# Transposing the normalized tiles by DMA instead of on TensorE, with three double steps free of fill work ahead of FFN1

## The diff under test

The transposes on TensorE and their copies out of PSUM by VectorE go. In their place SyncE issues four transposing DMAs per block, SBUF to SBUF, which write h1T directly. VectorE normalizes the four tiles 2, 3, 10 and 13 double steps behind the output projection, and the DMAs are placed one step behind each, while FFN2's last group of the previous block fills TensorE. Tiles 2 and 3 wait for the DMAs that read tiles 0 and 1, as they share their buffers. The 16 units of transposes leave QUOTA: 3 steps in place of 1 have no fill work, FFN1 is spread over 50 steps of 4 in place of 48, and the large step beside the gelu has 56 matmuls in place of 64. GpSimd's residual of tiles 2 and 3 moves from steps 36 and 39 to 31 and 36.

```diff
-U_D, U_T, U_F1, U_F2, U_END = 64, 128, 144, 400, 592
-QUOTA = [4] * 36 + [0] + [4] * 48 + [64, 4, 4, 28] + [4] * 39
+U_D, U_F1, U_F2, U_END = 64, 128, 384, 576
+QUOTA = [4] * 32 + [0] * 3 + [4] * 50 + [56, 4, 4, 28] + [4] * 39
-NG = 52
-G_D, G_T, G_F1, G_F2 = 8, 10, 14, 46
+NG = 48
+G_D, G_F1, G_F2 = 8, 10, 42
 def split(J):
-    if J < 256 + START and U_D < CUM[l] <= U_T:
+    if J < 256 + START and U_D < CUM[l] <= U_F1:
         return False
-    return QUOTA[l] == 4 and not U_T < CUM[l] <= U_F1
+    return QUOTA[l] == 4
+        ld_t = [sem("ld_t0"), sem("ld_t1")]
 def pe_post
-            for tt in range(4):
-                gi = G_T + tt
-                ...
-                pe_bank(e, group(pq, gi))
-                e.wait_ge(dve_h1b, 4 * pq + tt + 1)
-                ...
-                for cc in range(8):
-                    m = e.transpose(tb[:, cc * 128:(cc + 1) * 128],
-                                    h1b_sb[tt % 2][:, cc * 128:(cc + 1) * 128], idb[:])
-                m.then_inc(pe_fill, 1)
...
                         if hc == 0:
-                            e.wait_ge(dve_fill, group(pq, G_F1))
+                            e.wait_ge(ld_t[0], 32 * (pq + 1))
+                            e.wait_ge(ld_t[1], 32 * (pq + 1))
 def act_post
-                while l < due(U_T) + 4:
+                while l < due(U_F1) + 4:
 def dve_apply
             if which == 0 and tt >= 2:
-                e.wait_ge(pe_fill, group(pq, G_T + tt - 2) + 1)
+                e.wait_ge(ld_t[tt % 2], 16 * (2 * pq + 1))
-        def dve_transposed(e, pq, tt):
-            ...
-            e.tensor_copy(bass.AP(h1T_sb, tt * 128, [[4096, 128], [512, 8], [1, 128]]),
-                          pf[gi % 2][:].bitcast(BF16).rearrange("p (c t) -> p c t", c=8),
-                          ).then_inc(dve_fill, 1)
 def dve_post
-            for tt in range(2):
-                while l < due(U_D) + 2 + tt:
+            for tt in range(4):
+                while l < due(U_D) + (2, 3, 10, 13)[tt]:
                     yield
                     l += 1
                 dve_apply(e, pq, 0, tt)
             if pq:
                 nst, l = yield from dve_f2(e, pq - 1, 3, nst, l)
-            for tt in range(4):
-                ...
-                dve_transposed(e, pq, tt)
-                if tt < 2:
-                    dve_apply(e, pq, 0, tt + 2)
 def sp_post
+            for tt in range(4):
+                while l < due(U_D) + (3, 4, 11, 14)[tt]:
+                    yield
+                    l += 1
+                e.wait_ge(dve_h1b, 4 * pq + tt + 1)
+                if pq and tt == 0:
+                    e.wait_ge(pe_fill, group(pq - 1, G_F1 + NHC - 1) + 1)
+                e.dma_start_transpose(bass.AP(h1T_sb, tt * 128, [[4096, 128], [512, 8], [1, 128]]),
+                                      h1b_sb[tt % 2][:]).then_inc(ld_t[tt % 2], 16)
 def gp_post
-                    if l == (19, 22, 36, 39)[tt]:
+                    if l == (19, 22, 31, 36)[tt]:
                         gp_residual(e, pq, tt)
```

More of the change, by code:

```diff
@@ L117, in fill_bank @@
         return (u // 8) % 2
-    if u < U_T:
+    if u < U_F1:
         return F2_SEQ[u - U_D][0]
@@ L514, in pe_post @@
                 k = yield from pe_f2(e, pq - 1, 3, which, k)
-            for tt in range(4):
-                gi = G_T + tt
[L517 to L521, removed]
-                pe_bank(e, group(pq, gi))
-                e.wait_ge(dve_h1b, 4 * pq + tt + 1)
-                if pq == 0 and tt == 0:
-                    e.wait_ge(ld_id, 16)
-                tb = pf[gi % 2][:].bitcast(BF16)
-                for cc in range(8):
-                    m = e.transpose(tb[:, cc * 128:(cc + 1) * 128],
-                                    h1b_sb[tt % 2][:, cc * 128:(cc + 1) * 128], idb[:])
-                m.then_inc(pe_fill, 1)
             for hc in range(NHC):
@@ L815, in dve_apply @@
                             ALU.subtract, ALU.mult).then_inc(signal, 1)
-        def dve_transposed(e, pq, tt):
-            gi = G_T + tt
-            e.wait_ge(pe_fill, group(pq, gi) + 1)
-            e.tensor_copy(bass.AP(h1T_sb, tt * 128, [[4096, 128], [512, 8], [1, 128]]),
-                          pf[gi % 2][:].bitcast(BF16).rearrange("p (c t) -> p c t", c=8),
-                          ).then_inc(dve_fill, 1)
         def dve_f2(e, pq, q4, nst, l):
@@ L874, in dve_post @@
                 nst, l = yield from dve_f2(e, pq - 1, 3, nst, l)
-            for tt in range(4):
-                while l < due(U_T + 4 * tt + 4):
-                    yield
-                    l += 1
-                dve_transposed(e, pq, tt)
-                if tt < 2:
-                    dve_apply(e, pq, 0, tt + 2)
             for hc in range(NHC):
```

## What the kernel has to compute

```python
q, k, v = split_heads(x @ Wq + bq), split_heads(x @ Wk + bk), split_heads(x @ Wv + bv)
pattern = einsum('bhid,bhjd->bhij', k, q) / sqrt(64)
prob = softmax(pattern, axis=-2)                 # over the keys
out = einsum('bhis,bhid->bhsd', prob, v)
x = layernorm(x + concat(out) @ Wo + bo)
h = gelu(x @ w1 + b1)                            # exact gelu
x = layernorm(x + h @ w2 + b2)
```

## Where the time went without the edit

| | before |
|---|---|
| Time, median of 3 runs | 2865.84 us (2861.24 to 3074.87) |
| Profiled execution, own time | 2868.86 us |
| Its span, slowest core | 2867.3 us |
| Busy: PE, ACT, DVE, POOL | 2777.6, 2307.8, 1049.0, 717.0 us |
| Chain that ended last | PE 86%, issue 4%, DVE 4%, DMA 3%, ACT 2% |
| HBM traffic | 453.60 MB read, 61.87 MB written |
| Granted TensorE clock | 0.994 to 0.997 of full speed |

### Its profile

The page is one execution under the profiler, slowest core; times in us unless marked ns, Lnnn a source line. Parts: engine busy times, 40 slices in busy tenths (PEclk is TensorE's granted clock), DMA queues, the critical chain, the costliest instruction groups (busy, mean ns, idle before and its releaser), DMA issues.

```text
span 2867.3 us, 54685 instructions; the slowest of 8 cores (2848.4 to 2867.3 us)
## 1 busy us (share of the span) xinstructions
PE 2777.6 (97%) x21664; PEld 1124.9 (39%) x21664; DVE 1049.0 (37%) x1340; ACT 2307.8 (80%) x2237; POOL 717.0 (25%) x917
## 2 busy tenths in 40 slices
PE   6999999999998999999999999999999999999988
PEld 2444333333343334343443344433433343434343
DVE  3423333243333433443234333442244334432442
ACT  3322999999998999999999999999999999999410
POOL 0000000222232312251234123322333122512454
PEclk9999999999999999999999999999999999999999
DMA  9726998424463446444564457344634464445457
GB/s 286 258 96 149 158 164 155 140 100 137 148 222 125 166 145 208 181 168 142 164 210 140 155 189 238 137 144 136 230 137 166 151 221 163 166 134 167 139 168 239
DMA packets 119211, 483.35 MB, mean 169 GB/s; under 512 B 18096, under 2 KB 37680, under 8 KB 99120
## 3 DMA queue, kind: packets, MB, share of 16 engines
q0 software_dynamic: 67600, 240.21, 29.5%
q1 hardware_dynamic: 51360, 239.64, 24.2%
HBM read 453.60 MB, written 61.87 MB: 180 GB/s over the span
## 4 chain that ended last, share of the span: by engine, by line
PE 86%; issue 4%; DVE 4%; DMA 3%; ACT 2%; SPq 1%; POOL 0%; DVEq 0%; ACTq 0%; POOLq 0%
PE ps_od L429 35%; PE pf L369 16%; PE ps_s L400 15%; PE pf L368 10%; PE ps_od L427 3%; PE ps_s L299 3%; PE pf L316 2%; ACT es_sb L642 2%; PE ps_od L316 1%; DMA w_sb<-w_scr 1%; DMA h_sb<-x 1%; DVE dd_sb L786 1%; SPq L933 1%; DMA xst<-xt 1%; DMA xst<-wv 0%
## 5 line engine op out<-in xcount | busy, mean ns | idle before, releaser
L642 ACT ACTIVATE es_sb<-ps_s 128x1024 bf16<-128x1024 f32 x2048 | 2076.7, 1023 | 207.6 <-PE ps_s L400 95.5
L429 PE MATMUL ps_od<-es_sb,v_sb 64*128 64x512 bf16 x7008 | 1804.6, 378 | 0.0
L429 PEld LDWEIGHTS ps_od<-es_sb,v_sb 64*128 64x128 bf16 x7008 | 595.4, 94 | 652.4 <-PE ps_od L429 281.7
L400 PE MATMUL ps_s<-q_sb,k_sb 64*128 64x512 bf16 x4096 | 782.2, 378 | 31.3 <-ACT es_sb L642 11.8
L1068 POOL DMA_DIRECT2D w_sb<-w_scr x768 | 418.9, 547 | 1497.3 <-PE pf L369 1153.9
L369 PE MATMUL pf<-w_sb,hT_sb 64*128 64x512 bf16 x2824 | 725.0, 377 | 0.0
L369 PE MATMUL pf<-h1T_sb,w_sb 64*128 64x512 bf16 x2520 | 649.7, 378 | 0.0
L888 DVE TENSOR_SCALAR hT_sb<-pf,b_pp 128x512 bf16<-128x512 f32 x256 | 190.2, 743 | 522.1 <-PE pf L369 422.3
L400 PEld LDWEIGHTS ps_s<-q_sb,k_sb 64*128 64x128 bf16 x4096 | 200.7, 94 | 361.5 <-issue 109.5
L369 PEld LDWEIGHTS pf<-w_sb,hT_sb 64*128 64x128 bf16 x2824 | 261.9, 94 | 142.3 <-issue 1.0
L776 DVE COPY raw_sb<-ps_od 128x512 f32<-128x512 f32 x64 | 44.3, 692 | 726.5 <-PE ps_od L427 726.5
(11 more groups left out here) (72 smaller groups left out, 1554.0 us busy)
## 6 DMA issues: line engine op xcount, KB each, us to landing
w_sb<-w_scr POOLq DMA_DIRECT2D x768, 256.0 KB, 4.2
v_sb<-v_scr SPq DMA_DIRECT2D x64, 1536.0 KB, 7.7
k_sb<-k_scr SPq DMA_DIRECT2D x56, 1024.0 KB, 10.9
xst<-xt SPq DMA_DIRECT2D x16, 1024.0 KB, 12.9
w_scr<-w POOLq DMA_DIRECT2D x32, 512.0 KB, 11.8
h_sb<-x SPq DMA_DIRECT2D x32, 512.0 KB, 15.2
y<-h_sb SPq DMA_DIRECT2D x32, 512.0 KB, 10.3
v_scr<-vst POOLq DMA_DIRECT2D x8, 1536.0 KB, 7.2
```

The costliest lines, as they stand in the source:

```text
L400: m = e.matmul(ps_s[g % 2][:, hh * 512:(hh + 1) * 512], k_sb[p % 2][hh * 64:(hh + 1) * 64, kc * 128:(kc + 1) * 128], q_sb[hh * 64:(hh + 1) ...
L429: m = e.matmul(ps_od[hh][:], vals, probs, start=(kc == 0 and part == "lo"), stop=(kc == 31 and part == "hi"), tile_position=(r.start, 0))
L642: e.activation(es_sb[g % NES][:], ps_s[g % 2][:], AF.Exp, scale=SCALE,).wait_op(pe_s, g + 1, "sem-ge").then_inc(act_exp, 1)
```

## On the chip

New time over old: 1.0106, so slower.

| | before | after |
|---|---|---|
| Time, median | 2866.43 us | 2899.57 us |
| Ratio to before | | 1.0106, 95% interval 1.009 to 1.0123 |
| Profiled execution, own time | 2868.86 us | 2899.42 us |
| Its span, slowest core | 2867.3 us | 2897.8 us |
| Busy PE, ACT, DVE | 2777.6, 2307.8, 1049.0 us | 2769.2, 2310.4, 1036.3 us |

The kernel became 1% slower, some 30 us; 2863 us, and no more than 2896, had been forecast. TensorE is busy 8 us less and yet the span is 30 us longer. In some executions of any of these kernels the cores of one die run at a lower clock and take longer; ratios compare executions without that.

A forecast was written before the change was run, and what follows sets the result against it. TensorE was taken to bound the steady part, ScalarE's exponentials just fitting inside. From 2866 us, 10 us gained inside attention and 7 us lost waiting for transposes gave about 2863 us, range 2848 to 2896 us.

The forecast's parts named there:

- "Some 10 us" gained inside attention: Seven blocks inside attention: 1.5 us gained in each, 0.6 us from the empty steps and 0.9 us from the burst.
- the 0.9 of 1.75 us: Burst beside the gelu, 56 matmuls instead of 64: 0.9 us of the 1.75 us saved counts, as TensorE then awaits ScalarE.
- The last transpose runs into the K load: Last transpose, issued at about 942 on the queue holding V and K; K, put at 937.85, lands at 948.8.
- "TensorE waits 1 us a block, 7 us in all": Head of FFN1, start about 950.8: if the last transpose moves only after K and takes 3 us, TensorE waits this long.
- The eighth block, behind attention, "taken as even": The block after attention: the change was taken to bring neither gain nor loss there.
- The strongest way to the other side: Transposes of some 12 us, the last about 10 us late in seven blocks: 2926 us, slower by 2%; slower given 0.11.
- The range to 2896 us: Whole kernel: upper end of the forecast time range, 2848 to 2896 us.
- within 2% of before, which was given 0.88: Whole kernel: chance of a time within 2% of before; faster was given 0.01 and slower 0.11.

## Review

### Why the prediction was wrong

The main cause of the slowdown: the fourth transpose of each block is issued 4 us behind the K load of the next pair of heads, shares the DMA engines with the 2.6 MB of V, K and Q loads, and lands 12 to 18 us after its issue (14.3 us in the median) instead of in the 4.2 us of the run in which these loads were moved. TensorE stands still at the head of FFN1 for 3.4 to 10 us in each of six blocks, and works at half its clock for 3 to 6 us afterwards. With only these loads moved behind the transpose the kernel took 0.990 of the time before (interval 0.988 to 0.993) instead of 1.011.

- "Some 10 us" gained inside attention: right. An undisturbed block went from 303.8 to 302.4 us with the waits gone, 1.4 to 1.6 us, where 1.5 was forecast; over six blocks it was 11.2 us, as some blocks of before took longer still, on three cores by waits for weights. In the burst TensorE waits 0.9 us for ScalarE, as the 0.9 of 1.75 us had it.
- The last transpose runs into the K load: right as to what collides, issued 4.0 us behind K as forecast from the rows of before. The reason given, that it stands on the same queue, was wrong: with the loads on ScalarE's queue the wait was the same.
- "TensorE waits 1 us a block, 7 us in all": this step failed. It took 10.9 us for K to land, the median of all K loads of the kernel before, and 3 us for the transpose behind it, for which there was no row: 13.9 us from K's issue, when FFN1 would be ready after some 13. At this boundary K took 12.2 us in the median even before, and 13.7 us with the transpose beside it, and the transpose landed 4.5 us behind K: 18.3 us from K's issue. In the second block of core 5 it was 16.6 us, with FFN1 ready after 12.6, a wait of 4.0 us. Over the eight cores a wait is 5.8 us in the median, and the six come to 28 to 44 us a core, 37 us in the mean.
- The clock was left out of the sum altogether. On core 0 it cost 14.0 us (the busy time of each stretch of 2 us, times one less the granted clock there). With the 43.8 us of waits that is 57.8 us, and core 0's six blocks took 1871.9 us against 1815.4 with the loads moved, 56.5 us. On the other cores the two terms do not make up the whole loss: over all eight they come to 52 us in the mean (37.2 of waits, 14.8 of clock) where the loss is 56. The rest is the waits for FFN weights, 4.5 us in the mean (0 to 9.7 a core), of which the run with the loads moved has none over 0.2 us. What made those loads late was not traced.
- The eighth block, behind attention, "taken as even": from the seventh gelu to the eighth the kernel gained 5.9 us. The 32 transposes on TensorE there (3.1 us) and its waits for VectorE around them (3.3 to 4.4 us) are gone, while it waits longer for weights (5.1 to 7.5 us instead of 3.1 to 4.0).
- The strongest way to the other side, transposes of 12 us each that come 10 us late in seven blocks, for 2926 us, came true for the fourth transpose alone: it took that and more and came 3.4 to 10 us late in six blocks, but the first three of a block took 3 to 7 us and had landed long before FFN1.
- The range to 2896 us allowed for a wait of some 6 us a block and no more; without a price for the clock it was too narrow by 4 us. That the time stayed within 2% of before, which was given 0.88, is in part luck: some 18 us of gains stood against some 56 us of losses, which the sum had at 7.

The sum by what was measured: 11 us gained in the six blocks, 6 behind them and 1 ahead of them; 37 lost in waits for the transposes, 15 by the clock and 4.5 in waits for weights, so about +38 us. The cores' median span rose from 2856.6 to 2893.5 us, +37.

Two statements of the Trainium skill bear on this. Its page "DMA: Bandwidth & Descriptors", section "Issuing engines are not separate DMA queues", says that DMAs of the different issuing engines run on the same 16 DMA engines and interleave; the run with the loads on ScalarE's queue agrees, with 28 to 43 us of waits on a core where the loads on SyncE's queue had 30 to 44. Its page "Advanced Engine Details and Errata", section "X-Bar Transpose (TRN2)", says that transposing DMAs are as fast as ordinary ones; the traces agree where nothing large runs beside them, with 3.9 us for a 256 KB transpose and 4.3 us for a 256 KB load of weights, medians of the run with the loads moved. Beside the 2.6 MB both become slower, and the transpose more: 14.3 us in the median against 9.2 us for the 256 KB loads of weights issued within 2.5 us of it.

### What to carry to other kernels

When work moves from an engine to the DMA engines, look for the bulk loads in flight in the stretch from its issue to its use; its duration in a quiet stretch is not what it will take there. Another issuing queue does not help, but moving a load that has time (here V and K, needed 16 double steps later) by three steps took the kernel from 1.011 to 0.990 of the time before. And price a wait of TensorE of several microseconds with what it costs in clock behind it, here 14.0 to 15.5 us a core for waits of 28 to 44 us.

### What was not expected of the hardware

- A transposing DMA of 128x1024 bf16 makes 1056 packets, all under 512 B. Its instruction takes 1.25 us of SyncE in the median, but 3.7 to 8.9 us where SyncE's queue has the loads in front of it, and 1.3 to 3.0 us there with these loads on ScalarE's queue.
- TensorE ran at half clock (granted 0.57) for some 5 us after standing idle for 4 us. With 24 extra matmuls put ahead of the same wait, 5.36 us of work, and 1.24 us of idling left, it kept its clock.
- The time to landing of one and the same load differs with its place: for K it was 10.9 us in the median of the kernel before, but 12.2 us at the one boundary that mattered.
